# Fetching the out rows of the next lot behind the scatter of the lot before, in the expert stage of a graph and expert kernel

## The diff under test

The fetch gets row numbers of its own (`old_ids`, from `old_tags`, made right after a lot's final add), the scatter keeps `lot_ids`, made after the last part of the hidden rows. POOL goes expert by expert: within an expert it issues the fetch of the next lot directly behind the scatter of a lot, and waits for the landing of the scatter after that; for the first lot of an expert it fetches once the scatter before has landed.

```diff
--- before.py
+++ after.py
@@ -128,6 +128,8 @@
         tags_next = sb("tags_next", [P, HALVES, TAGS])
         lot_w = sb("lot_w", [P, HALVES])
         lot_f = sb("lot_f", [P, HALVES])
+        old_f = sb("old_f", [P, HALVES])
+        old_ids = sb("old_ids", [P, HALVES], i32)
         lot_ids = sb("lot_ids", [P, HALVES], i32)
         most = sb("most", [P, 4])
         scales = sb("scales", [P, 4])
@@ -265,10 +267,10 @@
         spot_uses = [-(-(TILES - s) // SPOTS) for s in range(SPOTS)]
         expert_in, up_in, down_in, prep_high = sem("expert_in"), sem("up_in"), sem("down_in"), sem("prep_high")
         lot_loaded, lot_taken, lotT_ready = sem("lot_loaded"), sem("lot_taken"), sem("lotT_ready")
-        hid_ps, hid_sb, res_ps, res_mid, res_sb, added, res_free = sem("hid_ps"), sem("hid_sb"), sem("res_ps"), sem("res_mid"), sem("res_sb"), sem("added"), sem("res_free")
+        hid_ps, hid_sb, res_ps, res_mid, res_sb, added = sem("hid_ps"), sem("hid_sb"), sem("res_ps"), sem("res_mid"), sem("res_sb"), sem("added")
         most_ready, most_out, all_most_in, scales_ready = sem("most_ready"), sem("most_out"), sem("all_most_in"), sem("scales_ready")
         act_high, dve_high = sem("act_high"), sem("dve_high")
-        hid_low, lot_high, tags_taken, tag_step = sem("hid_low"), sem("lot_high"), sem("tags_taken"), sem("tag_step")
+        hid_low, lot_high, tags_taken, tag_step, old_step, ids_free = sem("hid_low"), sem("lot_high"), sem("tags_taken"), sem("tag_step"), sem("old_step"), sem("ids_free")
         old_in, old_zero = sem("old_in"), sem("old_zero")
         dve_turns, gather_turns = sem("dve_turns"), sem("gather_turns")
         sp_turns = sem("sp_turns")
@@ -437,20 +439,39 @@
             pool.wait_ge(routed, 1)
             pool.wait_ge(stored, 16 * STORES)
             pool.wait_ge(old_zero, 1)
-            total = pool.value_load(lot_meta[0:1, X:X + 1, 0:1], min_val=X, max_val=LOTS)
-            with pool.Fori(0, total) as n:
-                pool.wait_ge(tag_step, n * 4 + 4)
+            pool_regs = [pool.alloc_register(f"pool_lots{i}") for i in range(4)]
+
+            def fetch_old(n):
+                pool.wait_ge(old_step, n * 2 + 2)
                 pool.sem_inc(gather_turns, 1)
                 for h in range(HALVES):
-                    pool.indirect_dma_start(lot_old[:, h, :], None, out, bass.IndirectOffsetOnAxis(lot_ids[:, h:h + 1], 0),
+                    pool.indirect_dma_start(lot_old[:, h, :], None, out, bass.IndirectOffsetOnAxis(old_ids[:, h:h + 1], 0),
                                             bounds_check=N - 1, oob_is_err=False).then_inc(old_in, 16)
+
+            def store_new(n):
                 pool.wait_ge(res_sb, n * HALVES + HALVES)
                 pool.sem_inc(gather_turns, 1)
                 for h in range(HALVES):
                     pool.indirect_dma_start(out, bass.IndirectOffsetOnAxis(lot_ids[:, h:h + 1], 0), lot_res[:, h, :], None,
                                             bounds_check=N - 1, oob_is_err=False).then_inc(added, 16)
+
+            def landed(n):
                 pool.wait_ge(added, n * 32 + 32)
-                pool.sem_inc(res_free, 1)
+                pool.sem_inc(ids_free, 1)
+
+            for e in range(X):
+                pool.load(pool_regs, lot_meta[0:1, e:e + 1, :])
+                start = pool.snap(pool_regs[0], min_val=0, max_val=LOTS)
+                rest = pool.snap(pool_regs[2], min_val=0, max_val=LOTS)
+                fetch_old(start)
+                with pool.If(rest > 0):
+                    with pool.Fori(0, rest) as j:
+                        store_new(start + j)
+                        fetch_old(start + j + 1)
+                        landed(start + j)
+                last = start + rest
+                store_new(last)
+                landed(last)
 
 
         @block.scalar
@@ -1020,7 +1041,7 @@
 
             regs2 = [v.alloc_register(f"dve_lots{i}") for i in range(4)]
             v.sem_inc(res_mid, HALVES)
-            v.sem_inc(res_free, 1)
+            v.sem_inc(ids_free, 1)
             v.sem_inc(hid_low, 4)
 
             def take_lot(n):
@@ -1031,16 +1052,18 @@
                 v.wait_ge(lot_high, n + 1)
                 v.scalar_tensor_tensor(lotT[:, 1], lot_psum, 2.0 ** Z_BITS, lotT[:, 0], ALU.mult, ALU.subtract).then_inc(lotT_ready, 1)
 
-            def lot_tags(n, e, step):
-                if step == 0:
-                    v.wait_ge(tags_taken, n + 1)
-                    v.wait_ge(res_free, n + 1)
-                    v.scalar_tensor_tensor(lot_w[:], tags_next[:, :, 3], float(e + 1), tags_next[:, :, 2], ALU.is_equal, ALU.mult).then_inc(tag_step, 1)
-                    v.tensor_scalar(lot_f[:], tags_next[:, :, 3], 0.0, 2.0 ** 20, ALU.is_equal, ALU.mult).then_inc(tag_step, 1)
-                else:
-                    v.wait_ge(tag_step, n * 4 + 2)
-                    v.tensor_tensor(lot_w[:], lot_w[:], tags_next[:, :, 1], ALU.add).then_inc(tag_step, 1)
-                    v.tensor_tensor(lot_ids[:], lot_f[:], tags_next[:, :, 0], ALU.add).then_inc(tag_step, 1)
+            def old_tags(n):
+                v.wait_ge(tags_taken, n + 1)
+                v.tensor_scalar(old_f[:], tags_next[:, :, 3], 0.0, 2.0 ** 20, ALU.is_equal, ALU.mult).then_inc(old_step, 1)
+                v.wait_ge(old_step, n * 2 + 1)
+                v.tensor_tensor(old_ids[:], old_f[:], tags_next[:, :, 0], ALU.add).then_inc(old_step, 1)
+
+            def lot_tags(n, e):
+                v.wait_ge(ids_free, n + 1)
+                v.scalar_tensor_tensor(lot_w[:], tags_next[:, :, 3], float(e + 1), tags_next[:, :, 2], ALU.is_equal, ALU.mult).then_inc(tag_step, 1)
+                v.tensor_tensor(lot_ids[:], old_f[:], tags_next[:, :, 0], ALU.add).then_inc(tag_step, 1)
+                v.wait_ge(tag_step, n * 3 + 1)
+                v.tensor_tensor(lot_w[:], lot_w[:], tags_next[:, :, 1], ALU.add).then_inc(tag_step, 1)
 
             def lot(n, e, ready):
                 for c in range(1, KH, 2):
@@ -1050,11 +1073,12 @@
                     v.scalar_tensor_tensor(hidT[:, 1, c - 1, :], hid[:, (c - 1) % 4, :], scales[:, 2:3], hidT[:, 0, c - 1, :], ALU.mult, ALU.subtract).then_inc(hid_low, 1)
                     v.wait_ge(dve_high, n * (KH // 2) + (c + 1) // 2)
                     v.scalar_tensor_tensor(hidT[:, 1, c, :], hid[:, c % 4, :], scales[:, 2:3], hidT[:, 0, c, :], ALU.mult, ALU.subtract).then_inc(hid_low, 1)
-                    if c in (3, 5):
-                        lot_tags(n, e, c // 2 - 1)
+                    if c == KH - 1:
+                        lot_tags(n, e)
                     if ready is not None:
                         prepare(ready, c - 1)
                         prepare(ready, c)
+                v.wait_ge(tag_step, n * 3 + 3)
                 take_lot(n + 1)
                 for h in range(HALVES):
                     v.wait_ge(res_ps, n * HALVES + (HALVES + h + 1))
@@ -1063,8 +1087,10 @@
                 for h in range(HALVES):
                     v.wait_ge(res_mid, n * HALVES + (HALVES + h + 1))
                     v.scalar_tensor_tensor(lot_res[:, h, :], lot_res[:, h, :], lot_w[:, h:h + 1], lot_old[:, h, :], ALU.mult, ALU.add).then_inc(res_sb, 1)
+                old_tags(n + 1)
 
             take_lot(0)
+            old_tags(0)
             for e in range(X):
                 v.load(regs2, lot_meta[0:1, e:e + 1, :])
                 start = v.snap(regs2[0], min_val=0, max_val=LOTS)
```

## The program it belongs to

```python
x = x + gnn(layernorm(x), ...)                 # 6250 rows of 256
# expert layer, with z = layernorm(x)
top_w, top_i = jax.lax.top_k(z @ Wg + bg, 2)   # 2 of 8 experts per row
top_w = softmax(top_w)
for e in range(8):                             # hidden width 1024
    h = gelu(z @ W1[e] + b1[e])
    out = out + w_dense[:, e:e + 1] * (h @ W2[e] + b2[e])
return x + out
```

## The kernel as it stood

| | |
|---|---|
| median of 3 runs | 3414.34 us (3406.89 to 3414.53) |
| the profiled execution | 3412.2 us, span 3410.0 us |
| TensorE matmul busy over the span | 2389.4 us (70%) |
| VectorE, ScalarE, POOL busy over the span | 1778.7, 1144.9, 1863.2 us |
| stretch 3230 to 3280 us: TensorE, VectorE, ScalarE, POOL busy | 44.56, 29.70, 22.61, 15.74 us of 50 |
| granted TensorE clock in that stretch | 1.00 |
| fetches (L445), scatters (L450): count, mean ns | 106, 1088; 106, 1021 |

### Profiler output for the unedited kernel

The page is one execution under the profiler, slowest core; times in us unless marked ns, Lnnn a source line. Parts: engine busy times, 40 slices in busy tenths (PEclk is TensorE's granted clock), DMA queues, the critical chain, the costliest instruction groups (busy, mean ns, idle before and its releaser), DMA issues.

```text
span 3410.0 us, 82548 instructions
## 1 busy us (share of the span) xinstructions
PE 2389.4 (70%) x19188; PEld 1788.5 (52%) x19189; DVE 1778.7 (52%) x4910; ACT 1144.9 (34%) x2245; POOL 1863.2 (55%) x1915
## 2 busy tenths in 40 slices
PE   0145677777788788456677888889770388888887
PEld 0012344555566666123455566677660267777776
DVE  4833444555555555333445555555643366665565
ACT  0100122333344444011223344455431254544443
POOL 2277777666555552677777777665207423333332
PEclk9855788989999999557889999999955699999999
DMA  5243434433333332333344444333414232221221
GB/s 156 74 127 105 142 116 118 113 104 104 107 100 94 93 94 74 97 100 114 113 117 120 121 124 123 110 110 109 135 38 148 94 121 64 75 62 59 64 63 50
DMA packets 178120, 345.55 MB, mean 101 GB/s; under 512 B 36062, under 2 KB 115386, under 8 KB 177816
## 3 DMA queue, kind: packets, MB, share of 16 engines
q0 software_dynamic: 90864, 245.38, 24.4%
q10 hardware_dynamic: 64764, 74.01, 6.9%
q1 hardware_dynamic: 22316, 24.52, 2.5%
HBM read 283.55 MB, written 62.39 MB: 101 GB/s over the span
## 4 chain that ended last, share of the span: by engine, by line
PE 31%; POOL 21%; issue 21%; DMA 11%; DVE 10%; DVEq 3%; ACTq 1%; ACT 1%; POOLq 0%; SPq 0%
POOL ring L415 17%; PE bank L1154 14%; PE sum_banks L1134 6%; DMA edge_work<-out,lot_ids 5%; PE sum_banks L1135 5%; DMA out<-edge_work,lot_ids 4%; PE bank L1146 3%; POOL lot_in L434 2%; DMA ring<-table,row_tab 2%; DVE sel L814 1%; DVEq L805 1%; ACTq L471 1%; PE sum_banks L1237 1%; DMA lot_in<-edge_work 1%; POOL edge_work L445 1%
## 5 line engine op out<-in xcount | busy, mean ns | idle before, releaser
L415 POOL DMA_INDIRECT ring<-table,row_tab x1568 | 1505.4, 960 | 786.7 <-SPq L330 382.6
L1154 PE MATMUL bank<-weights,stage 128*128 128x256 f16 x5292 | 863.7, 287 | 26.8 <-ACT stage L498 24.1
L532 ACT ACTIVATE stage<-sum_banks,inv 128x256 f16<-128x256 f32 x784 | 328.0, 472 | 871.6 <-DVE inv L847 453.2
L1154 PEld LDWEIGHTS bank<-weights,stage 128*128 128x128 f16 x5292 | 512.5, 102 | 167.7 <-issue 66.0
L1134 PE MATMUL sum_banks<-ring,sel 128*128 x1568 | 455.6, 291 | 161.1 <-DVE sel L814 84.3
L1134 PE MATMUL sum_banks<-ring,sel_more 128*128 x780 | 247.0, 318 | 389.2 <-DVE sel_more L822 253.5
L822 DVE TENSOR_SCALAR sel_more<-lane,win_off,key_tab 128x128 f16 x780 | 270.6, 348 | 462.3 <-SPq L323 404.8
L814 DVE SCALAR_TENSOR_TENSOR sel<-lane,win_off,key_tab 128x256 f16<-128x256 f16 x792 | 349.3, 482 | 256.6 <-PE bank L1154 251.9
L1135 PE MATMUL sum_banks<-ring,sel 128*128 x1568 | 455.3, 291 | 0.0
L498 ACT ACTIVATE stage<-bank 128x1024 f16<-128x1024 f16 x392 | 403.0, 1028 | 15.1 <-PE bank L1146 14.8
L1134 PEld LDWEIGHTS sum_banks<-ring,sel_more 128*128 x780 | 79.1, 101 | 564.5 <-issue 559.8
(11 more groups left out here) (266 smaller groups left out, 2719.1 us busy)
## 6 DMA issues: line engine op xcount, KB each, us to landing
ring<-table,row_tab POOLq DMA_INDIRECT x1568
weights<-L_ffn_W ACTq DMA_DIRECT2D x96, 178.5 KB
stage<-L_ffn_W ACTq DMA_DIRECT2D x16, 1024.0 KB, 6.8
edge_work<-lot_in SPq DMA_DIRECT2D x55, 260.0 KB, 2.8
lot_in<-zero ACTq DMA_DIRECT2D x47, 260.0 KB
table<-edge_work ACTq DMA_DIRECT2D x7, 896.0 KB, 4.1
table<-edge_work ACTq DMA_DIRECT2D x49, 128.0 KB
out<-acc SPq DMA_DIRECT2D x6, 1024.0 KB
```

The source lines that it names most:

```text
L415: pool.indirect_dma_start(ring_rows[:, b % RING, 0:2 * D], None, tables[layer], bass.IndirectOffsetOnAxis(row_tab[:, b:b + 1], 0)).then_in ...
L532: act.activation(mean16[:, slot, h, 0:D], ps_sum[slot][h][:, 0:D], ACT.Copy, scale=inv[:, ds(c * 2 + h, 1)]).then_inc(mean_high[layer], 1)
L1154: return [pe.matmul(ps_out[par], rows[:, xp * KD + k, :], w16[:, wp, k, r * D:(r + 1) * D], start=part == 0 and n == 0, stop=part == PARTS ...
```

## Forecast, written ahead of the run

A 12.68 us loop per lot was taken to bound the expert stage, with TensorE the limit afterwards. Nearly all of 65.7 us, about 5 of 14.8 us and 2 us gave 3414 - 72 = 3342 us, 8 in 10 between 3330 and 3364.

## Measured

Faster: a run takes 2.7% less time than it did.

The kernel after takes 3319.36 us (median of 4 runs, 3318.77 to 3323.72) for 3413.27 us before: a ratio of 0.9731 with a 95% interval of 0.9714 to 0.9748.

A forecast was written before the change was run, and what follows sets the result against it.

The forecast's parts named there:

- A loop around TensorE sets the pace: Expert stage, the last 700 us: TensorE is busiest, but a loop around it takes 12.68 us per lot.
- The loop shrinks to 9.0 us: Expert stage: final add to scatter 1.8 us, issues 2.3 us, then 0.3 us, fetch to add 4.6 us.
- The danger named ahead of the run: Fetch and scatter in one queue delay each other: at 13.3 us per lot, 53 lots give 3447 us; slower, chance 0.03.
- 12.68 - 1.24 = 11.4 us: Expert stage: TensorE's own work per lot, about 11.4 us, which becomes the limit, the fetch landing some 2.4 us early.
- the 65.7 us: Expert stage: 56 waits of TensorE's second products for hidden rows that VectorE makes late; nearly all to be gained.
- the 14.8 us: Expert stage: TensorE's waits for the transposed next lot; about 5 us of them to be gained.
- 2 us at the end: Last lot of the expert stage: its add no longer waits, a gain of 2 us.
- VectorE is late because it waits in the middle of a lot: Expert stage: VectorE waits mid-lot for the scatter before to land, then 2.34 us more for the fetched out rows.
- The next lot is taken about 10 us behind the start of the final add: Expert stage: taking the next lot, 1.7 us, is ready at about 10 us, needed at 11.4.
- The first lots of an expert fetch behind the landing and lose little: Expert beginnings: the fetch after the landing reaches the add just in time; otherwise under 1 us lost in each of seven.

## Looking back

### Why the prediction was right in direction and mechanism, and too small

The main cause of the 94 us: in the kernel before, a closed loop set the time of a lot of 256 rows: final add, scatter of the sums, landing, row numbers, fetch of the next rows, next final add. It took 12.68 us. The change takes the landing and the row numbers out of it: from the scatter's first issue to the fetch's it was 6.3 us (3209.04 to 3215.33 in the trace before) and is 2.6 us (3101.92 to 3104.54 in the trace after). That cuts the loop to about 9 us, and TensorE, which needs 10.92 us per lot, becomes the limit. With a third of TensorE's second products left out, the kernel before kept its 682.9 us in the expert stage (681.6 us with all of them), and its lots took 12.52 us even where the granted clock was 1.00. In the kernel after, TensorE is busy 400.00 of 400 us from 2900 us on, and the stage takes 593.7 us.

- *A loop around TensorE sets the pace, and TensorE only waits in it.* Right, by that run.
- *The loop shrinks to 9.0 us, and TensorE becomes the limit.* Right. In the one lot of the kernel after in which the loop ran without slack, it took 8.89 us (1.82 to the scatter's issue, 2.87 to the fetch's, 4.20 to the add). Elsewhere the add follows at TensorE's pace, and of 53 adds the profile's list of waits has one that waited for a fetch, for 2.2 us, at the beginning of an expert; TensorE was not held up by it. The danger named ahead of the run, that fetch and scatter in one queue delay each other until the loop passes 12.7 us, did not come about.
- *TensorE's own work is 12.68 - 1.24 = 11.4 us per lot, and the gain is nearly all of the 65.7 us, about 5 of the 14.8 us and 2 us at the end.* This is the step that failed: TensorE's own work is 10.92 us. The waits were sized about right. Those of the second products fell by 61.8 us, those for the next lot by 3.6 us (they went altogether but for the lots in which weights are prepared, and grew there), and the end behind the last scaling of a result shrank by 1.9 us. What was left out is what a stop costs beyond its idle time. The profile gives a matmul 0.273 us (an end that it models), but in a row one starts every 0.109 us. Idle time is counted from the end of the last one, which is 0.164 us later than its successor could have started. TensorE in one lot of the kernel before:

```profile
3209.94 2.78 PE L1284 MATMUL sum_banks<-weights,edge_work 128*128 128x256 f16 x24
3213.92 2.79 PE L1284 MATMUL sum_banks<-weights,edge_work 128*128 128x256 f16 x24 [1.19 <-DVE edge_work L1050]
...
3216.92 1.48 PE L1274 MATMUL sum_banks<-edge_work,weights 128*128 128x256 f16 x12 [0.20 <-DVE edge_work L1032]
```

- The 24 products from 3209.94 on would have let the next start at 3212.56; it started at 3213.92, 1.36 us late, where the row says 1.19. The stop before the next lot cost 0.38 us, where the row says 0.20. Together that is 1.74 us in this lot, where the forecast took off 1.24, and it is the whole of 12.66 - 10.92, the distances of the first products of two lots before and after. Over the stage, 95 stops fewer at 0.164 us are an estimate of 15.6 us, beside the 65.4 us of waits: 81.0 of the 87.9 us.
- The granted clock was at nothing in the forecast and gave some of the rest. From the first scaling to 2900 us it was 0.96 with 157.7 us of matmuls before and 0.99 with 166.8 us after, by which the slower clock cost an estimate of 6.3 and 1.7 us. That leaves some 2 us of the stage without an account, and the 6 us between the two medians' difference and the spans' is scatter.
- The Trainium skill, "TensorE: Matmul & The Clock Gate", section "Part 2: What happens when you issue a matmul", says that the drain of one matmul overlaps the next, so that a lone matmul takes longer than its share in a stream. The 0.273 and 0.109 us agree with that.
- *VectorE is late because it waits in the middle of a lot.* Half right: the wait is there, but VectorE was late because the loop was long. With that wait alone put back into the kernel after (and counters of 16 bits, which each expert reads once), VectorE stood 78.8 us in all, and the expert stage grew by 3.7 us, from 593.7 to 597.4 us.
- *The next lot is taken about 10 us behind the start of the final add, in time, with little room.* Right that it is in time, and too cautious in size: with the add at 3100.12, VectorE's last operation on the next lot began at 3107.90 and ended 8.5 us behind the add; the next products began at 3110.38.
- *The first lots of an expert fetch behind the landing and lose little.* Right: from one scaling to the next the kernel after takes 10.91 to 11.01 us in 45 of 52 cases, the beginnings of the experts without weights to prepare among them; the other seven stand where weights are prepared.

What the parts of the change are worth, taken in one order, is read from the length of the expert stage (681.6 us before). The three kernels between the two ends have counters of 16 bits, which cost the stage little: with them and a third of the second products left out it took 682.9 us. With one buffer of row numbers, the row numbers made in one go when the landing is seen, and not split around a pair of hidden parts: 639.7 us. With one buffer, made in one go behind the last part: 626.1 us. With two buffers, and the fetch still behind the landing: 613.8 us. With the fetch directly behind the scatter: 593.7 us. So the part that the change's name puts first gives the last 20 us. The lots of the kernel with the numbers made late and of the one with two buffers go through the same loop by way of the landing, and most take about 11.3 us in both; of the 12.3 us between them 9.5 us lie in the first 15 lots, in which six of the eight experts begin.

The overlap of the last step pays because a landing is mostly delay. In the chain of waits of the kernel before, the 128 KB of a scatter's second half take 2.44 us to land, in which nobody in the loop has work:

```profile
3210.36 2.44 DMA out<-edge_work,lot_ids
```

The Trainium skill, "DMA: Bandwidth & Descriptors", section "Anatomy of one DMA — SWDGE (gpsimd) path", puts about 2.0 us of such a DMA in a fixed part that is mostly the write's receipt. With its figures the estimate for 128 KB is 2.3 us; the 2.44 us of this trace are near it.

What stays open: why it takes 4.2 us from a fetch's first issue to its add with the numbers made late and 4.8 us with the numbers made together (from 3512.47 to 3516.68 and from 3503.66 to 3508.48). The load of the next lot falls at different places beside it, but no run isolates that.

### What to carry to other kernels

Where an engine waits in every turn, look for the closed loop behind the wait and add it up step by step; the next longest limit, not the sum of the waits, says what shortening it gives. Take TensorE's own time per turn from the spacing of its matmuls in an unbroken row (count times 0.109 us here), not from the period less its waits: each stop here cost 0.164 us more than the idle time shown. Before a buffer is doubled, see whether the step that fills it is merely cut in two: moving two small operations together gave 42 of the 88 us of the expert stage here, with no second buffer.

### What the runs showed of the hardware

TensorE, busy 400.00 of 400 us, kept a granted clock of 1.00, 2.4 GHz, from 2900 to 3300 us. The kernel before, busy 433.67 of 490 us from 2900 us on, kept 1.00 as well. With a third of the second products left out and TensorE busy 77 to 82 of 100 us, the granted clock lay between 0.88 and 0.98 in the six stretches of 100 us from 3100 to 3700 us: the engine with less to do had the lower clock.

Reading loop counters as 16-bit words in place of 32-bit words cost some 365 us over the graph layers, whether packed or not (3713.35 us unpacked, 3709.91 us packed): one read of 20 counters into TensorE's registers took 1.36 us with 32-bit words and 4.75 us with 16-bit words, 0.07 and 0.24 us per counter. What makes the reads of 16-bit words slower no run shows.

With the wait in the middle of a lot put back into the kernel after, VectorE stood idle for 78.8 us for POOL's signal, and the expert stage grew by 3.7 us: this idle time lay outside the loop that closed last.
